# Scores from part products stacked along the contracted rows, regrouped by transfers inside SBUF, mixed in fp32, with two sets of banks under the maxima

## The diff under test

- The parts are stacked along the contracted dimension: 96 rows hold high, high, low of the keys against high, low, high of the queries, and one matmul per head and bank of 512 keys gives the whole product. A step u of scores covers 4 heads and 32 queries (one bank pair, ps_s), first dots, then angles.
- ScalarE copies the dots, and squares the angles, to fp32 in SBUF (by_head). For each group of 16 queries, eight transfers inside SBUF, each from 16 partitions to 16 partitions of 8 KB, put 8 heads and 8 queries on 64 partitions (by_query, four slots).
- GpSimd squares the regrouped dots. Mixing reads fp32 data and fp32 weights: 3 kinds, 2 halves, 2 banks, 12 matmuls of 64x64x512. ps_a has two sets of banks, and scores run five steps ahead.
- The orthonormal queries are no longer made one image ahead and stored in HBM: made_ready makes them for each half block from pm, a stack of small factors, into the second half of q_s.
- h is kept in HBM (h_d) in place of SBUF, loaded and stored by block.

```diff
...
+            for j, part in enumerate((0, 0, 1)):
+
+                for i in range(4):
+                    sp.dma_start(pm_all[j * HD:(j + 1) * HD, 0:B * CK, i], parts[i * HD:(i + 1) * HD, :, part, i * HD:(i + 1) * HD]
+                                 ).then_inc(stores.sem, 16)
...
-        mix_h = m.sb("mix_h", [P, 3, P // 2], F16)
-        mix_l = m.sb("mix_l", [P, 3, P // 2], F16)
-        keys = m.sb("keys", [P, 2, 2, N], F16)
+        keys = m.sb("keys", [3 * HD, H, N], F16)
         v = m.sb("v", [P, NT, C])
-        q_bd = m.sb("q_bd", [P, 2, 8, 4, P // 2], F16)
-        s_h = m.sb("s_h", [P, 2, 3, 2, 512], F16)
-        s_l = m.sb("s_l", [P, 2, 3, 2, 512], F16)
-        dd = m.sb("dd", [P, 2, 512])
-        gg = m.sb("gg", [P, 2, 512])
+        q_s = m.sb("q_s", [3 * HD, 2, 2, H, P // 2], F16)
+        pm = m.sb("pm", [3 * HD, H, HD], F16)
+        by_head = m.sb("by_head", [P, 2, 2, 2, 2, 512])
+        by_query = m.sb("by_query", [P, 4, 2, 2, 512])
+        dd = m.sb("dd", [P, 2, 2, 512])
+        hb = m.sb("hb", [P, 1, C])
+        hx = m.sb("hx", [P, 1, C])
...
-        ps_d = m.ps("ps_d", [P, 2, 512])
-        ps_g = m.ps("ps_g", [P, 2, 512])
-        ps_a = m.ps("ps_a", [P, 2, 512])
+        ps_s = m.ps("ps_s", [P, 2, 512])
+        ps_a = m.ps("ps_a", [P, 2, 2, 512])
...
+                for j, part in enumerate((0, 1, 0)):
+                    sp.dma_start(q_s[j * HD:(j + 1) * HD, hf, 0], dr["queries"][ds(b, 1), part, :, :, ds(col, 64)]).then_inc(q_in[hf].sem, 16)
...
+                for j, part in enumerate((0, 0, 1)):
+                    sp.dma_start(keys[j * HD:(j + 1) * HD], dr["keys"][ds(b, 1), part]).then_inc(k_in.sem, 16)
...
+            def gather(blk, g, free):
+
+                t, pb, slot = g % 4, g // 2 % 2, g % 2
+                if not slot:
+                    sp.wait_ge(d_out.sem, d_out.done(blk * NG + g + 1))
                     sp.sem_inc(pass_s, 1)
+                    sp.wait_ge(g_out.sem, g_out.done(blk * NG + g + 1))
+                    sp.sem_inc(pass_s, 1)
+                if free:
+                    sp.wait_ge(mix_mm.sem, mix_mm.done(blk * NG + g - 4))
+                    sp.sem_inc(pass_s, 1)
+                for i in range(4):
+                    for hq in range(2):
+                        sp.dma_start(by_query[hq * 4 + i::H, t], by_head[i * HD + slot:(i + 1) * HD:2, pb, hq]).then_inc(turned_in[t].sem, 16)
+
+            def work(b, nb, blk, follow, first=False, enter=False, last=False):
+
+                if isinstance(blk, int):
+                    blk0, blk1 = blk - 1, blk + 1
+                else:
+                    blk0, blk1 = sp.snap(blk - 1), sp.snap(blk + 1)
+                for g in range(NG):
+                    if g == 0 and not last:
+                        sp.wait_ge(g_mm.sem, g_mm.done(blk * NG + 3))
+                        sp.sem_inc(pass_s, 1)
+                        queries(*follow, 0)
+                    if g == 2 and not last:
+                        sp.wait_ge(g_mm.sem, g_mm.done(blk * NG + 7))
+                        sp.sem_inc(pass_s, 1)
+                        if isinstance(follow[1], int) and follow[1] == 0:
+                            keys_of(follow[0])
+                        queries(*follow, 1)
+                    if not (last and g >= 4):
+                        gather(*((blk, g + 4) if g < 4 else (blk1, g - 4)), True)
...
-            def low_parts(s, k, second):
-
-                pool.wait_ge(rh_done.sem, rh_done.done(s))
...
+            def factors(n, b, made):
+
+                if made is not None:
+                    pool.wait_ge(new_mm.sem, new_mm.done(made))
+                    pool.sem_inc(pass_g, 1)
+                nc.gpsimd.tensor_copy(pm[:].rearrange("p (g i) n -> p g i n", g=CK), pm_all[:, ds(b * CK, CK)]).then_inc(pm_set.sem, 1)
+
+            def squared(s, t, m, k, second):
+
+                pool.wait_ge(turned_in[t].sem, turned_in[t].done(m))
                 if second:
-
                     pool.wait_ge(mix_mm.sem, mix_mm.done(s - 2))
-                nc.gpsimd.tensor_tensor(s_l[:, k, 1], dd[:], s_h[:, k, 1], ALU.subtract).then_inc(rl_done.sem, 1)
-                pool.wait_ge(gg_done.sem, gg_done.done(s))
-                nc.gpsimd.tensor_tensor(s_l[:, k, 2], gg[:], s_h[:, k, 2], ALU.subtract).then_inc(gl_done.sem, 1)
+                nc.gpsimd.tensor_tensor(dd[:, k], by_query[:, t, 0], by_query[:, t, 0], ALU.mult).then_inc(dd_done.sem, 1)
...
-            def features(s, k, start, second, routed=None, made=None):
-
-                act.wait_ge(d_mm.sem, d_mm.done(s))
-                if not start:
-
-                    act.wait_ge(rl_done.sem, rl_done.done(s - 1))
-                nc.scalar.activation(dd[:], ps_d[:], ACT.Square, scale=DX).then_inc(dd_done.sem, 1)
-                if second:
-
-                    act.wait_ge(mix_mm.sem, mix_mm.done(s - 2))
-                nc.scalar.copy(s_h[:, k, 0], ps_d[:]).then_inc(dh_done.sem, 1)
-                if routed is not None:
-                    scaled(routed)
-                if made is not None:
-                    new_high(made)
-                act.wait_ge(g_mm.sem, g_mm.done(s))
-                nc.scalar.activation(s_h[:, k, 2], ps_g[:], ACT.Square, scale=GX)
-                if not start:
-
-                    act.wait_ge(gl_done.sem, gl_done.done(s - 1))
-                nc.scalar.activation(gg[:], ps_g[:], ACT.Square, scale=GX).then_inc(gg_done.sem, 1)
+            def dots(u, pb, hq, before):
+
+                act.wait_ge(d_mm.sem, d_mm.done(u))
+                for t, m in before:
+                    act.wait_ge(turned_in[t].sem, turned_in[t].done(m))
+                nc.scalar.copy(by_head[:, pb, hq, 0], ps_s[:]).then_inc(d_out.sem, 1)
+
+            def angles(u, pb, hq):
+                act.wait_ge(g_mm.sem, g_mm.done(u))
+                nc.scalar.activation(by_head[:, pb, hq, 1], ps_s[:], ACT.Square, scale=GX).then_inc(g_out.sem, 1)
...
+            def new_high(n, hf, bank):
+                act.wait_ge(new_mm.sem, new_mm.done(n))
+                nc.scalar.copy(q_s[:, hf, 1].rearrange("p h n -> p (h n)"), ps_t[0:3 * HD, bank * 4:(bank + 1) * 4].rearrange("p t n -> p (t n)")
+                               ).then_inc(new_hi.sem, 1)
...
-            def low_dots(s, k):
-
-                dve.wait_ge(dh_done.sem, dh_done.done(s))
-                nc.vector.tensor_tensor(s_l[:, k, 0], ps_d[:], s_h[:, k, 0], ALU.subtract).then_inc(dl_done.sem, 1)
-
-            def high_squares(s, k, second):
-                dve.wait_ge(dd_done.sem, dd_done.done(s))
-                if second:
-
-                    dve.wait_ge(mix_mm.sem, mix_mm.done(s - 2))
-                nc.vector.tensor_copy(s_h[:, k, 1], dd[:]).then_inc(rh_done.sem, 1)
-
             def maximum(s, g, x):
                 dve.wait_ge(mix_mm.sem, mix_mm.done(s))
-                nc.vector.tensor_reduce(mx[:, g % 2, x:x + 1], ps_a[:, x], AX_X, ALU.max).then_inc(mx_done.sem, 1)
+                nc.vector.tensor_reduce(mx[:, g % 2, x:x + 1], ps_a[:, g % 2, x], AX_X, ALU.max).then_inc(mx_done.sem, 1)
...
+            def made_ready(n, hf, blk, bank, s):
+
+                pe.wait_ge(q_in[hf].sem, q_in[hf].done(blk))
+                pe.wait_ge(pm_set.sem, pm_set.done(blk))
+                if s is not None:
+                    pe.wait_ge(pt_done.sem, pt_done.done(s))
+                pe.sem_inc(mix_gate, 1)
+                flat = ps_t[:].rearrange("p t n -> p (t n)")
+                for h in range(H):
+                    for j in range(3):
+                        last_mm = pe.matmul(flat[j * HD:(j + 1) * HD, bank * 512 + h * 64:bank * 512 + (h + 1) * 64], pm[:, h], q_s[:, hf, 0, h],
+                                            start=True, stop=True)
+                last_mm.then_inc(new_mm.sem, 1)
+
+            def scores(blk, g, kind, start):
+
+                u = blk * NG + g
+                if kind:
+                    pe.wait_ge(d_out.sem, d_out.done(u))
+                    if g % 4 == 0:
+                        pe.wait_ge(new_lo.sem, new_lo.done(2 * blk + g // 4))
+                else:
+                    if g % 4 == 0:
+                        pe.wait_ge(q_in[g // 4].sem, q_in[g // 4].done(blk))
+                    if g == 0:
                         pe.wait_ge(k_in.sem, k_in.done(blk // NT))
                     if not start:
-
-                        if kind:
-                            pe.wait_ge(gg_done.sem, gg_done.done(s - 1))
-                        else:
-                            pe.wait_ge(dl_done.sem, dl_done.done(s - 1))
-                    for mh in range(2):
-                        for n, (qp, kp) in enumerate(((0, 0), (0, 1), (1, 0))):
-                            for x in range(2):
-                                for hq in range(2):
-                                    c = x * 2 + hq
-                                    last_mm = pe.matmul(ps[c * 32:(c + 1) * 32, mh],
```

(172 more changed lines are left out.)

242 lines of the change are left out of this document (80 added, 162 removed).

## What the kernel has to compute

```python
q, k, v = qkv[0], qkv[1], qkv[2]                  # of layernorm(h)
qgr, _ = jnp.linalg.qr(q)
kgr, _ = jnp.linalg.qr(k)
attn_grass = jnp.einsum('bhnd,bhmd->bhnm', qgr, kgr) ** 2 * grassman_scale
dots = jnp.einsum('bhnd,bhmd->bhnm', q, k)
a = jnp.concatenate([dots * scale, dots ** 2 * riem_scale, attn_grass], axis=1)   # 24 maps
a = (a - bn_mean[:, None, None]) * inv + bn_beta[:, None, None]
a = jnp.einsum('oc,bcnm->bonm', conv_w, a) + conv_b[None, :, None, None]          # 24 maps mixed to 8
a = jax.nn.softmax(a, axis=-1)
out = jnp.einsum('bhnm,bhmd->bhnd', a, v)
```

## The kernel as it stood

| | |
|---|---|
| median of 3 runs | 4580.22 us (4580.13 to 4582.93) |
| profiled execution, its span | 4582.62 us, 4580.7 us |
| busy over the span: TensorE, VectorE, ScalarE, GpSimd | 92%, 76%, 69%, 64% |
| TensorE, VectorE, ScalarE, GpSimd busy from 1000 to 2000 us | 979, 804, 793, 727 us |
| DMA in that stretch | 11% of 16 engines, 26 GB/s |
| groups from 1000 to 3000 us (2320 transposes, 8 a group) | 290, so 6.9 us each |
| VectorE passes of a group over a score tile: split of dots, cast of squares, two maxima, copy of the transposes | 1.22, 0.70, 2 x 0.68, 1.22 us |
| ScalarE: four passes over a score tile, two exponentials | 1.02, 1.01, 1.05, 1.05, 2 x 0.69 us |
| GpSimd: two splits | 2 x 2.15 us |
| issue of one query load (0.77 us each: four in 3.07 us) | 32 KB, lands after 2.2 us |

### Its profile

The page is one execution under the profiler, slowest core; times in us unless marked ns, Lnnn a source line. Parts: engine busy times, 40 slices in busy tenths (PEclk is TensorE's granted clock), DMA queues, the critical chain, the costliest instruction groups (busy, mean ns, idle before and its releaser), DMA issues. The chain is left out here.

```text
span 4580.7 us, 161481 instructions
## 1 busy us (share of the span) xinstructions
PE 4205.8 (92%) x63217; PEld 2676.4 (58%) x63217; DVE 3482.5 (76%) x7338; ACT 3173.0 (69%) x5128; POOL 2954.2 (64%) x1966
## 2 busy tenths in 40 slices
PE   7860799999999999999999999999999999959997
PEld 4540466666666665666566656666666666636665
DVE  6668688878878887888788878887888788736664
ACT  1210688777778787888788877877788778736663
POOL 1125577777777776777677767777777777725555
PEclk9985899999999999999999999999999999969998
DMA  3440200110011001010100010001000100038874
GB/s 112 122 125 9 62 21 21 30 33 22 23 30 31 21 21 40 22 24 21 40 21 21 23 40 22 23 21 40 21 21 22 42 22 21 22 102 195 195 186 108
DMA packets 397500, 228.39 MB, mean 50 GB/s; under 512 B 251671, under 2 KB 365256, under 8 KB 396120
## 3 DMA queue, kind: packets, MB, share of 16 engines
q1 hardware_dynamic: 362776, 188.16, 15.7%
q0 software_dynamic: 28608, 33.86, 3.8%
q10 hardware_dynamic: 6016, 5.08, 0.4%
HBM read 125.95 MB, written 96.28 MB: 49 GB/s over the span
## 5 line engine op out<-in xcount | busy, mean ns | idle before, releaser
L957 POOL TENSOR_TENSOR p_s_l<-p_dd,p_s_h 128x1024 f16<-128x1024 f32 x512 | 1101.0, 2150 | 772.8 <-DVE p_s_h L1175 771.4
L1084 ACT ACTIVATE p_p<-p_ps_a,p_st 128x512 f32<-128x512 f32 x1024 | 705.2, 689 | 695.1 <-DVE p_st L1184 655.2
L959 POOL TENSOR_TENSOR p_s_l<-p_gg,p_s_h 128x1024 f16<-128x1024 f32 x512 | 1100.7, 2150 | 43.2 <-ACT p_gg L1051 40.0
L1399 PE MATMUL p_ps_d<-p_keys,p_q_bd 128*32 128x512 f16 x12288 | 787.9, 391 | 25.4 <-DMA p_keys<-parts_d 24.4
L1179 DVE TENSOR_REDUCE p_mx<-p_ps_a 128x1 f32<-128x512 f32 x1024 | 698.9, 683 | 121.7 <-PE p_ps_a L1420 115.7
L1399 PE MATMUL p_ps_g<-p_keys,p_q_bd 128*32 128x512 f16 x12288 | 759.8, 382 | 0.0
L1227 DVE COPY p_pt<-p_ps_t 128x1024 f32<-128x1024 f32 x512 | 622.2, 1215 | 39.1 <-PE p_ps_t L1442 39.1
L1168 DVE TENSOR_TENSOR p_s_l<-p_ps_d,p_s_h 128x1024 f16<-128x1024 f32 x512 | 622.1, 1215 | 14.8 <-ACT p_s_h L1041 14.5
L1420 PE MATMUL p_ps_a<-p_s_h,p_mix_h 64*64 64x512 f16 x6144 | 609.3, 385 | 13.3 <-issue 12.9
L1420 PE MATMUL p_ps_a<-p_s_h,p_mix_l 64*64 64x512 f16 x6144 | 598.1, 376 | 0.0
L1399 PEld LDWEIGHTS p_ps_g<-p_keys,p_q_bd 128*32 128x32 f16 x12288 | 452.0, 137 | 220.0 <-issue 9.7
(11 more groups left out here) (218 smaller groups left out, 5707.8 us busy)
## 6 DMA issues: line engine op xcount, KB each, us to landing
p_wt<-weights_d SPq DMA_DIRECT2D x78, 512.0 KB, 4.0
p_rows<-sorted_d SPq DMA_DIRECT2D x39, 520.0 KB, 6.5
p_q_bd<-parts_d SPq DMA_DIRECT2D x512, 32.0 KB, 2.2
all_h<-p_hc SPq DMA_DIRECT2D x64, 128.0 KB, 2.1
v_d<-p_vs SPq DMA_DIRECT2D x64, 128.0 KB, 2.0
parts_d<-p_qt_hi SPq DMA_DIRECT2D x32, 256.0 KB, 3.2
parts_d<-p_qt_lo SPq DMA_DIRECT2D x32, 256.0 KB, 3.6
p_piece<-in_w SPq DMA_DIRECT2D x64, 128.0 KB, 2.3
```

The costliest lines, as they stand in the source:

```text
L957: nc.gpsimd.tensor_tensor(s_l[:, k, 1], dd[:], s_h[:, k, 1], ALU.subtract).then_inc(rl_done.sem, 1)
L959: nc.gpsimd.tensor_tensor(s_l[:, k, 2], gg[:], s_h[:, k, 2], ALU.subtract).then_inc(gl_done.sem, 1)
L1084: nc.scalar.activation(p[:, g % 2, x], ps_a[:, x], ACT.Exp, scale=1 / MX, bias=st[:, 0, g, x:x + 1], accum_out=st[:, 1, g, x:x + 1]).then_ ...
L1399: last_mm = pe.matmul(ps[c * 32:(c + 1) * 32, mh], q_bd[:, g // 4, kind * 4 + qp * 2 + hq].rearrange("p h m -> p (h m)")[:, 2 * (g % 4) + ...
```

## A guess before measuring

TensorE was taken to bound attention: 6.9 - 1.9 (scores) + 0.7 (mixing) + 0.3 (queries, waits) = 6.0 us a group. 512 x 0.9 = 460 us off, less some 40, gave 4160 us, range 4000 to 4600.

## On the chip

Faster: a run takes 1.4% less time than it did.

The kernel after takes 4514.55 us (median of 4 runs, 4507.38 to 4519.7) against 4580.18 before: a ratio of 0.9855, with a 95% interval of 0.9838 to 0.9872. That is faster by 66 us, 1.5%, where 420 were forecast: inside the range of 4000 to 4600 us, but 354 us above the time that was named.

A forecast was written before the change was run, and what follows sets the result against it.

The forecast's parts named there:

- filling and unlucky waits: Whole kernel: some 40 us taken off the 460 us gain for filling the longer pipeline and unlucky waits.
- TensorE bounds attention: Attention stage: TensorE is busy 979 of every 1000 us, and a group of 16 queries takes 6.9 us.
- the sum of its work: TensorE per group: 6.9, less 1.9 for scores, plus 0.7 for mixing and 0.3 for queries and waits: 6.0 us.
- The price of fp32: Mixing on TensorE: 57 ns per fp32 matmul of 128 columns, four column tiles abreast, so 2.75 us for 12 matmuls.
- Waits on ps_s's single buffer perhaps 0.1: Scores on TensorE: waiting for the single ps_s buffer adds perhaps 0.1 us to each group.
- None binds: Attention's other engines: VectorE and GpSimd lose about half their work, ScalarE two of four 1.05 us passes; none limits.
- The transfers: Regrouping DMA per group: 1 MB at 304 GB/s is 3.45 us, eight issues 3.0 us; both fit under TensorE.
- The strongest way to a slower kernel: Regrouping inside SBUF at some 140 GB/s or 0.9 us an issue: groups 7.5 us, about 4890 us; slower 0.23.

## Looking back

### Why the prediction was wrong

**The main cause.** TensorE's work fell as forecast, but most of the gain came back as its own waiting. A group had 6.9 us before, nearly all of it work; after the change it has 5.95 us of work and 0.78 us beyond it, 6.73 in all. Nearly all of the 0.78 TensorE stands; some 0.07 of it are pieces that ran at 1.2 GHz in place of 2.4 behind its longest stands, for which the forecast had no term. The forecast had 6.0 with 0.1 of waiting. 0.73 us more than forecast in 512 groups are 374 us; the start is 26 us later, the experts took 7 us less, and the forecast had set 40 us aside for filling and unlucky waits: 353 us, and it missed by 354. The waits have three main sources, each shown by a run of its own:

- Dots and angles share one pair of banks, so the angles wait until ScalarE has copied the dots out: 0.26 us in the usual group. With only the dots' matmuls moved ahead of the last part of mixing, the kernel took 4401.7 us, 113 less.
- ScalarE's copy itself is at times held until late transfers have emptied its target. With a quarter of their bytes the kernel took 4432.9 us, 82 less. Only some 46 of these are waits behind the transposes; most of the rest are pieces that had run at 1.2 GHz behind the longest stalls, and waits before the products with v.
- VectorE is held in some instructions while GpSimd squares the regrouped dots, and copies the transposes late. With half of the squares left out the kernel took 4446.9 us, 68 less.

The gains overlap: the first two together gave 4359.9 us, 155 less and not 195. What is left there is mostly waiting on VectorE's copies (60.9 us in 2000) and on the loads of keys (42.0), the latter not tried alone. After the change TensorE waited up to 7.9 us for the keys of an image, 30.5 us from 1000 to 3000 us, and before it up to 3.6 and 14.0; the forecast had nothing for that.

**TensorE bounds attention, and the sum of its work: right, the sum in part by luck.** Forecast were 0.9 us for the scores, 2.75 for the fp32 mixing, 1.02 for the transposes. Measured were 1.10, 2.90 and 1.02, so 0.35 us more; the block's other pieces and the new queries, some 1.3 us in the forecast, took 0.93 and made up for it. The price of fp32, read from the product of v and the transposed exponentials, where four column tiles run abreast, held within 6% for four 64x64 tiles too.

**"Waits on ps_s's single buffer perhaps 0.1": this step failed.** All of TensorE's waiting stood at 0.1 us a group, where 0.7 came. It was a guess and not an addition. In the usual group ScalarE's copy begins 0.66 us after the dots' first matmul, takes 1.02 us (as such a pass did before), and the angles follow 0.15 us later: 1.83 us from dots to angles. The dots' own 0.55 us and the transposes' 1.02 cover 1.57 of them; 0.26 us are left in every such group.

**"None binds" for the other engines: wrong as it was read.** Both were to lose about half their work; VectorE went from 804 to 620 us of 1000 and GpSimd from 727 to 388. Yet their busy shares don't show that one holds the other: scaling a block's rows took 0.41 us before and 1.66 us on average after the change, and in 33 of 37 blocks it ended 0.14 to 0.16 us after GpSimd's multiply ended. The extra time stood before the copy that TensorE waited for, and with half of the squares left out that wait fell from 35.4 to 7.5 us in 2000.

**The transfers: the conclusion half right, both sizes wrong.** The forecast had 304 GB/s, taken from loads and stores between HBM and SBUF, and 0.38 us an issue, taken from a plain store. Inside SBUF the 8 KB packets ran at 14.0 GB/s an engine, 224 GB/s in all, and an issue took 0.63 us, also with a quarter of the bytes. So the eight issues of a group fill 5.0 of its 6.73 us, not 3.0 of 6.0. They fit, as was said, but about once a block ScalarE waits for one that is late (37 times, 96.7 us in 2000); what makes these late was not tried by itself, and with a quarter of the bytes ScalarE still waited 84.0 us. The Trainium skill, DMA: Bandwidth & Descriptors, section "Where 436 GB/s comes from", gives 435 GB/s as what binds a transfer within SBUF; these transfers of 16 rows ran at 224, and the measurement decides.

**The strongest way to a slower kernel** was groups of 7.5 us, paced by transfers at some 140 GB/s or by issues of 0.9 us. It did not come: they ran at 224 GB/s with issues of 0.63 us, and a group took 6.73.

**The start of attention.** The forecast had nothing for the stage before. The first score came at 510.1 us and not at 484.1: the load that opens the small inverses is issued at 343.2 us in place of 325.1, behind 16 stores of query and key parts an image in place of 8. That these stores are the reason was not tried.

**The doubled banks.** With one set under the maxima, and the other pair given to the scores, the kernel took 4963.3 us, 449 more, and mixing waited 1.4 us a group for the exponentials: the shorter the scores become, the less they cover the exponentials.

### What to carry to other kernels

When a change shortens the engine that bounds a loop, add up the round trip of each buffer that this engine shares with another (its matmul, the copy, both handings over) against the work that lies between in its queue; what was covered by 2.8 us of scores need not be covered by 1 us of transposes. Place the work in the queue so that the longest piece lies behind the write that another engine must empty: here the order of one call was worth more than the whole change (113 us against 66). Take the price of a transfer from one of the same kind (same ends, same shape), and its issue as a cost of its own.

### What the runs showed of the hardware

- VectorE's scaling of 256 fp32 elements a row, all in SBUF, stood still while GpSimd's multiply over 1024 fp32 elements ran: 1.80 us in place of 0.41, with an end 0.15 us behind GpSimd's. Not all of VectorE is held: the maxima that it reads from PSUM kept their 0.68 us, and its shift of a maximum, one element a row in SBUF, kept 0.21 us in 232 runs wholly within a multiply. The Trainium skill, Trainium Architecture — The Big Picture, section "What this means for kernel authors", says that of SBUF's engine side only the port pair shared by these two contends, as "an exclusive lock (not a bandwidth split)"; the scaling, which waited out the whole multiply, agrees.
- After the dots were moved it was another instruction that was held, the cast of two indices a row, with 1.52 us on average in place of 0.16. The scaling took its 0.41 us there. Which of the two was hit changed with the order of TensorE's work.
- A transfer of 16 rows inside SBUF takes 0.63 us to issue, with 8 KB as with 2 KB a row. 8 KB packets inside SBUF took 584 ns, and from HBM 309.
- TensorE's granted clock fell from 2.4 to 1.2 GHz during stands of 3.4 to 7.9 us and stayed there for 7 to 10 us; in such a stretch the first mixing took 3.62 us in place of 1.88.
